# Mixture-of-experts feed-forward: gate and up products with the weight block stationary instead of the rows

## The diff under test

In gate and up a 128x128 block of the weights is now stationary and the 128 rows of x move. The result is h transposed, with hidden units on the partitions, so the down product can use it at once: the transposes of h, their PSUM banks and their copies are gone. The number of matmuls in gate and up rises from 24 per tile, of 512 or 384 columns, to 84 of 128 columns; each has its own weight load as before, and the computed address is now in the load instead of in the matmul. Down keeps its shapes; its output alternates between banks 4 and 5 instead of using bank 6 alone. A tile's first half of down now comes at the end of its own step, the second half in the next one.

```diff
-            def products(o, x_hi, x_lo, e, unit, start, n, first, last):
-                def w(v, half):
-                    return v[:, bass.ds(e * (2 * WEXP) + (2 * unit + half) * I + start, n)]
-                mm(o, x_hi, w(w_hi, 0), start=first, stop=False)
-                mm(o, x_hi, w(w_lo, 1), start=False, stop=False)
-                return mm(o, x_lo, w(w_hi, 0), start=False, stop=last)
+            def of_expert(v, e, unit, half, start, n):
+                return v[:, bass.ds(e * (2 * WEXP) + (2 * unit + half) * I + start, n)]
...
             def gate_up(t, e, h):
...
-                    for f in range(DC):
-                        last = products(bank[2 * h + m][:, 0:n], halves.bitcast(F16)[:, f * P:(f + 1) * P],
-                                        halves.bitcast(BF16)[:, D + f * P:D + (f + 1) * P],
-                                        e, f * 2 + m, c0 * P, n, f == 0, f == DC - 1)
+                    for c in range(c0, c1):
+                        o = bank[2 * h + m][:, (c - c0) * P:(c - c0 + 1) * P]
+                        for f in range(DC):
+                            hi = of_expert(w_hi, e, f * 2 + m, 0, c * P, P)
+                            lo = of_expert(w_lo, e, f * 2 + m, 1, c * P, P)
+                            tokens = slice(f * P, (f + 1) * P)
+                            mm(o, hi, x_hi[:, tokens], start=(f == 0), stop=False)
+                            mm(o, hi, x_lo[:, tokens], start=False, stop=False)
+                            last = mm(o, lo, x_hi[:, tokens], start=False, stop=(f == DC - 1))
                     last.then_inc(s_full, 1)
...
             def down(t, e, h):
...
+                        o = bank[4 + t.parity][:, done:done + part]
+                        w_up = of_expert(w_hi, e, 2 * DC + unit, 0, start, part)
+                        w_rest = of_expert(w_lo, e, 2 * DC + unit, 1, start, part)
+                        mm(o, hi, w_up, start=(c == 0), stop=False)
+                        mm(o, hi, w_rest, start=False, stop=False)
+                        last = mm(o, lo, w_up, start=False, stop=(c == IC - 1))
...
             def expert_step(t):
-                before_t = t.plus(-1)
                 e = expert_of(t)
                 pe.wait_ge(experts_ready, e + 1)
                 gate_up(t, e, 0)
                 if not t.is_first():
-                    e_b = expert_of(before_t)
-                    flip_h(before_t, 1)
-                    down(before_t, e_b, 0)
+                    before_t = t.plus(-1)
+                    down(before_t, expert_of(before_t), 1)
                 if not (isinstance(t.pair, int) and t.at() == NT - 1):
                     flip_in(t.plus(1))
                 gate_up(t, e, 1)
-                if not t.is_first():
-                    down(before_t, e_b, 1)
-                flip_h(t, 0)
+                down(t, e, 0)
```

More of the change, by code:

```diff
@@ L256, in adaln_moe @@
         hsp = [share(n) for n in width]
-        ht = [share(n) for n in width]
         yo = share(2 * D).rearrange("p (b d) -> p b d", b=2)
@@ L328, in adaln_moe @@
         lo_done = [sem(f"lo_done{h}") for h in range(2)]
-        ht_mm = [sem(f"ht_mm{h}") for h in range(2)]
-        ht_done = [sem(f"ht_done{h}") for h in range(2)]
-        y_mm = sem("y_mm")
+        d_mm = [sem(f"d_mm{h}") for h in range(2)]
         meta_step = sem("meta_step")
@@ L678, in round_h @@
                 if not t.is_first():
-                    act.wait_ge(ht_mm[h], t.at())
+                    act.wait_ge(d_mm[h], t.at())
                 nc.scalar.copy(hsp[h].bitcast(F16)[:, 0:n], hh[h]).then_inc(hi_done[h], 1)
@@ L1052, in rest_of_h @@
                                         ALU.subtract).then_inc(lo_done[h], 1)
-            def copy_ht(t, h):
-                dve.wait_ge(ht_mm[h], t.at(1, 1))
-                if not t.is_first():
-                    dve.wait_ge(y_mm, t.at())
-                nc.vector.tensor_copy(ht[h].bitcast(I32), bank[4 + h][:, 0:width[h]].bitcast(I32)).then_inc(ht_done[h], 1)
             def meta(t):
@@ L1071, in weigh @@
                 p = t.parity
-                dve.wait_ge(y_mm, t.at(1, 1))
+                dve.wait_ge(d_mm[1], t.at(1, 1))
                 dve.wait_ge(meta_step, t.at(2, 2))
-                nc.vector.tensor_scalar(yo[:, p, :], bank[6][:, 0:D], weight[:, p:p + 1], None, ALU.mult).then_inc(yo_done, 1)
+                nc.vector.tensor_scalar(yo[:, p, :], bank[4 + p][:, 0:D], weight[:, p:p + 1], None, ALU.mult).then_inc(yo_done, 1)
             def expert_step(t):
@@ L1080, in expert_step @@
                     rest_of_unit(u)
-                if not t.is_first():
-                    copy_ht(t.plus(-1), 1)
                 rest_of_h(t, 0)
@@ L1085, in expert_step @@
                     rest_of_unit(u)
+                if not t.is_first():
+                    weigh(t.plus(-1))
+                for u in units[2:3]:
+                    rest_of_unit(u)
                 if not (isinstance(t.pair, int) and t.at() == NT - 1):
                     rest_of_xs(t.plus(1))
-                for u in units[2:3]:
+                for u in units[3:4]:
                     rest_of_unit(u)
@@ L1091, in expert_step @@
                 hidden(t, 1)
[L1092 to L1096, removed]
                 for u in units[4:]:
                     rest_of_unit(u)
-                copy_ht(t, 0)
+                rest_of_h(t, 1)
                 for u in units:
@@ L1118, in _ @@
                 with dve.If(n == t + 1):
-                    copy_ht(Tile(t // 2, t % 2), 1)
                     weigh(Tile(t // 2, t % 2))
@@ L1283, in gate_up @@
                 c0, c1 = HALF[h]
-                n = (c1 - c0) * P
-                halves = xsp[:, t.parity]
+                x_hi = xsp[:, t.parity].bitcast(F16)
+                x_lo = xsp[:, t.parity].bitcast(BF16)[:, D:2 * D]
                 if h == 0:
@@ L1295, in gate_up, with down @@
                     last.then_inc(s_full, 1)
-            def flip_h(t, h):
+            def down(t, e, h):
                 c0, c1 = HALF[h]
+                n = c1 - c0
                 pe.wait_ge(hi_done[h], t.at(1, 1))
                 pe.wait_ge(lo_done[h], t.at(1, 1))
[L1301 to L1316, removed]
+                if h == 0 and not t.is_first(2):
+                    pe.wait_ge(yo_done, t.at(1, -1))
                 for c in range(c0, c1):
-                    hi = ht[h].bitcast(F16)[:, (c - c0) * P:(c - c0 + 1) * P]
-                    lo = ht[h].bitcast(BF16)[:, (n + c - c0) * P:(n + c - c0 + 1) * P]
+                    hi = hsp[h].bitcast(F16)[:, (c - c0) * P:(c - c0 + 1) * P]
+                    lo = hsp[h].bitcast(BF16)[:, (n + c - c0) * P:(n + c - c0 + 1) * P]
@@ L1324, in down @@
                         part = min(D - done, I - start)
-                        last = products(bank[6][:, done:done + part], hi, lo, e, 2 * DC + unit, start, part,
-                                        c == 0, c == IC - 1)
+                        o = bank[4 + t.parity][:, done:done + part]
[4 more added lines that the diff above has]
+                        last = mm(o, lo, w_up, start=False, stop=(c == IC - 1))
                         done += part
-                if h == 1:
-                    last.then_inc(y_mm, 1)
+                last.then_inc(d_mm[h], 1)
             def expert_step(t):
-                before_t = t.plus(-1)
                 e = expert_of(t)
@@ L1353, in _ @@
                     t = Tile(i // 2, i % 2)
[L1354 to L1357, removed]
+                    down(t, expert_of(t), 1)
 FIRST = 4
```

## The computation

```python
E, K, H, I = (8, 2, 256, 896)
probs = jax.nn.softmax(jnp.einsum('th,eh->te', x, w_gate), axis=-1)
topw, topi = jax.lax.top_k(probs, K)
topw = topw / jnp.sum(topw, axis=-1, keepdims=True)
comb = jnp.sum(jax.nn.one_hot(topi, E, dtype=x.dtype) * topw[..., None], axis=1)
g = jnp.einsum('th,eih->eti', x, w1)
u = jnp.einsum('th,eih->eti', x, w3)
h = jax.nn.silu(g) * u
out = jnp.einsum('eti,ehi->eth', h, w2)
y = jnp.einsum('te,eth->th', comb, out)
```

## Baseline

| | us |
|---|---|
| median of 3 runs | 503.89 |
| span of the profiled execution | 502.6 |
| PE (matmul) busy | 417.5, 3000 matmuls |
| PEld (weight load) busy | 301.7, 3036 loads |
| DVE (VectorE) busy | 317.8 |
| ACT (ScalarE) busy | 239.3 |
| POOL (GpSimd) busy | 167.9 |
| window 225 to 250: PE, DVE, ACT busy | 23.80, 23.34, 18.75 |
| window 350 to 400: PE, DVE, ACT busy | 49.69, 28.42, 21.17 |
| last gap of PE (before L1307) | 6.30 |

### Its profile

One profiled execution on the slowest core, in us unless ns is written; L12 is line 12 of the kernel. 1 busy time (PEld: TensorE's weight loads), 2 busy tenths in 40 slices (PEclk: granted clock), 3 DMA queues, 4 the chain that ended last, 5 costly groups with the idle time before them and its releaser, 6 DMA issues.

```text
span 502.6 us, 11618 instructions
## 1 busy us (share of the span) xinstructions
PE 417.5 (83%) x3000; PEld 301.7 (60%) x3036; DVE 317.8 (63%) x971; ACT 239.3 (48%) x490; POOL 167.9 (33%) x170
## 2 busy tenths in 40 slices
PE   5162899999997406899999999999999999999942
PEld 2031687877786303566666676676766767666631
DVE  1377578888873686999975556555565555655530
ACT  2121476677664427787754343443434434344320
POOL 2032348777753521354531212112121121211211
PEclk9766699999999557999999999999999999999986
DMA  8815367677667146621212122121221212212111
GB/s 236 260 65 209 84 218 258 252 258 251 228 224 284 40 116 232 241 33 31 31 32 31 33 35 38 31 31 32 36 36 31 31 32 36 36 31 34 33 25 14
DMA packets 24174, 52.72 MB, mean 105 GB/s; under 512 B 3851, under 2 KB 18972, under 8 KB 23656
## 3 DMA queue, kind: packets, MB, share of 16 engines
q1 hardware_dynamic: 15538, 38.70, 23.2%
q0 software_dynamic: 8032, 13.15, 13.0%
q10 hardware_dynamic: 576, 0.53, 0.3%
HBM read 42.10 MB, written 12.36 MB: 108 GB/s over the span
## 4 chain that ended last, share of the span: by engine, by line
PE 53%; issue 12%; POOL 10%; DVE 9%; DMA 8%; SPq 3%; ACT 2%; POOLq 0%; DVEq 0%; ACTq 0%
PE bank L1272 15%; PE bank L1270 14%; PE bank L1271 13%; DMA w_all<-in_x 5%; PE bank L1307 5%; POOL routed_rows L517 4%; DMA routed_rows<-both,slot 2%; POOL both L476 2%; DVE both L1051 2%; PE bank L1279 2%; PE bank L1194 1%; DVE w_all L978 1%; POOL q_ L481 1%; POOL r_y L481 1%; POOL pw_idx L473 1%
## 5 line engine op out<-in xcount | busy, mean ns | idle before, releaser
L1270 PE MATMUL bank<-w_all,both 128*128 x576 | 176.0, 309 | 4.2 <-DVE both L1038 2.8
L1272 PE MATMUL bank<-w_all,both 128*128 x576 | 174.0, 308 | 2.0 <-issue 0.2
L1271 PE MATMUL bank<-w_all,both 128*128 x541 | 162.5, 304 | 0.0
L538 POOL DMA_INDIRECT out_rows<-both,tok x36 | 55.9, 1553 | 205.0 <-DVE both L1074 195.8
L680 ACT CAST both<-both 128x512 f16<-128x512 f32 x72 | 40.7, 565 | 78.3 <-DVE both L1046 78.3
L1270 PEld LDWEIGHTS bank<-w_all,both 128*128 128x128 f16 x576 | 56.8, 99 | 31.2 <-issue 7.1
L1272 PEld LDWEIGHTS bank<-w_all,both 128*128 128x128 bf16 x576 | 56.8, 99 | 27.5 <-issue 0.7
L1271 PEld LDWEIGHTS bank<-w_all,both 128*128 128x128 f16 x576 | 56.7, 98 | 26.0 <-issue 0.8
L1046 DVE TENSOR_TENSOR both<-both,bank 128x512 f32<-128x512 f32 x72 | 44.6, 619 | 43.5 <-PE bank L1272 40.0
L673 ACT ACTIVATE both<-bank 128x512 f32<-128x512 f32 x72 | 38.9, 540 | 47.9 <-PE bank L1272 47.9
L1051 DVE TENSOR_TENSOR both<-both 128x512 bf16<-128x512 f32 x72 | 50.3, 699 | 8.3 <-ACT both L680 8.3
(11 more groups left out here) (155 smaller groups left out, 572.2 us busy)
## 6 DMA issues: line engine op xcount, KB each, us to landing
w_all<-in_w_exp SPq DMA_DIRECT2D x16, 1008.0 KB, 5.1
w_all<-in_w_exp SPq DMA_DIRECT2D x2, 2688.0 KB, 9.5
both<-routed_rows SPq DMA_DIRECT2D x37, 129.0 KB, 2.0
both<-in_x_t SPq DMA_DIRECT2D x16, 128.0 KB, 2.1
w_all<-in_w_in SPq DMA_DIRECT2D x1, 1536.0 KB, 17.9
w_all<-in_x SPq DMA_DIRECT2D x1, 1536.0 KB, 26.8
w_all<-in_c_w SPq DMA_DIRECT2D x1, 768.0 KB
routed_rows<-pad_rows SPq DMA_DIRECT2D x5, 129.0 KB, 3.6
```

Of the source, the lines that this page charges most:

```text
L538: nc.gpsimd.indirect_dma_start(out, bass.IndirectOffsetOnAxis(ap=tok[t.parity][:, 0:1], axis=0), yo[:, t.parity, :], None, compute_op=ALU. ...
L1270: mm(o, x_hi, w(w_hi, 0), start=first, stop=False)
L1271: mm(o, x_hi, w(w_lo, 1), start=False, stop=False)
L1272: return mm(o, x_lo, w(w_hi, 0), start=False, stop=last)
```

## On the chip

The edit cost 26.0% of the run time.

The kernel after takes 634.99 us (median of 4 runs, 634.17 to 635.70) against 503.61 us for the kernel before beside it: 1.260 times as long, 95% interval 1.256 to 1.263. The direction was forecast, the size was not: 131 us more instead of 56.

The account below looks back on a forecast made before the run. The prediction took TensorE as the bound, its instruction supply outweighing saved columns: about 9.6 us per tile against 7.85, 37 x 1.75 = 65 us more, less 4 at the end. It predicted 560 us, range 478 to 605.

Parts of the forecast that it names:

- The pace of a group: TensorE's instruction supply: 0.29 us per group of three, lowered to 0.23 to 0.27; 36 groups take 8.3 to 9.7 us per tile.
- The fixed costs: TensorE, each tile: an estimated 0.5 us for waits, the expert loads and the loop's branch, on top of the groups.
- The columns: TensorE: fourteen 128-column transposes go, 0.77 us per tile, 28 us over 37 tiles; by columns alone about 473 us.
- The end: After the last branch: only the second half of down is left, some 4 us less.
- The other side: TensorE's sequencer: 0.12 us steps belong to restarting after a wait, otherwise 0.055 us per pair; tiles 7 us, kernel about 475; chance 0.24.

## Review

### Why the prediction had the direction right and the size wrong

**The main cause.** The change made TensorE wait for its own instructions. Each group of three products needs two weight addresses computed from the expert number, at about 0.125 us each. Before, 16 groups per tile, with matmuls of 256 to 512 columns for the most part, hid them. After, 36 groups, 28 of them of 128-column matmuls, did not; and with the sequencer no longer ahead, the loads of the expert numbers came into view as well. The proof: with constant weight addresses in gate and up alone, everything else as in the changed kernel, it took 501.16 us instead of 634.99; with a third computed address per group it took 763.91; and constant addresses in the kernel before left it at 503.68 us against 503.48 (ratio 1.000).

**The pace of a group: the value right, in part by luck.** The prediction read 0.29 us per group of three from twelve steps between weight loads in the kernel before, where it took nothing but the sequencer to be at work, and lowered this to 0.23 to 0.27. The kernel after shows 0.254 (15 groups in 3.81 us). But the reading was wrong for eight of the twelve steps. Their matmuls have 256 columns, and the array itself spaces these by 0.11 us; only the last four steps have 128:

```profile
205.17 0.27 PE L1272 MATMUL bank<-w_all,both 128*128 x1
205.28 0.27 PE L1270 MATMUL bank<-w_all,both 128*128 x1
205.93 0.22 PE L1270 MATMUL bank<-w_all,both 128*128 x1
205.99 0.22 PE L1271 MATMUL bank<-w_all,both 128*128 x1
```

Those with 256 columns keep the same 0.11 us in the changed kernel with all addresses constant (loads at 360.70, 360.81 and 360.92 us there), where PE never waits. The one group of 128-column matmuls in the stretch takes 206.20 - 205.93 = 0.27 us, close to what came. The reason given for the lower value was false, too: that the upper half of a weight is now addressed once for two products. The counts of instructions fit two computed addresses per group in both kernels: constant addresses take 1152 = 36 x 16 x 2 instructions out of the kernel before and, in gate and up alone, 2016 = 36 x 28 x 2 out of the kernel after.

**The fixed costs: the step that failed.** The prediction added an estimated 0.5 us per tile for waits, expert loads and the loop's branch, from no row. Over two steps of the timeline (23.42 us between two loads at the same place), the stretches of weight loads take 8.91 us per tile for all 36 groups, within the forecast 8.3 to 9.7, and the two flips of x 0.22. The six gaps between the stretches take 2.58 us per tile (with the ordinary step of some 0.1 us between two loads in each), five times the 0.5. They are 1.50 and 1.10 us at the head of a step, where an expert number is loaded and every second time the loop branches, 1.11 and 0.89 at the second load, and 0.23 and 0.33 at the start of the first half of down. With the second load taken out the kernel took 610.15 us, 0.71 us less per step; how the gap at the head divides among load, waits and branch was not measured. In the kernel before, the sequencer is ahead and these costs do not show; once it sets the pace, it has no lead that could hide them. Over 36 tiles 2.1 us too little are 75 us, as much as the forecast missed by. That the two agree so well is chance, since smaller errors cancel. The forecast's own terms add up to 565 us and not 560, and the end came out some 10 us longer than forecast, which both add to the miss; the first tiles lose less than the steady ones, and the increase was counted for 37 tiles where only 34 distances between weighings and the end carry it, which both take from it.

**The columns: right, and worthless.** TensorE was said never to rest between 225 and 482 us before; it was busy for 253.48 of these 257 us, so time per tile was rightly taken as its time. The transposes were said to free 0.77 us per tile. With every expert address constant and no expert loads the changed kernel takes 7.21 us per tile against 7.85, 0.64 less, and 482.53 us in all, against some 473 to 475 that were named for this. The gain is real, but only where instructions come fast enough. The Trainium skill ("TensorE: Matmul & The Clock Gate", table at the top) states a queue of 64 instructions at TensorE. This fits what is seen with constant addresses in gate and up, where the computed addresses of the first half of down stay hidden behind a fast row; no run measured its depth.

**The end: wrong sign.** A shorter rest of down was to give back 4 us. The last two weighings are 623.80 - 606.85 = 16.95 us apart after, against 493.43 - 482.14 = 11.29 before. The idle stretch at the last branch grew from 6.30 to 10.42 us. It was 6.8 with no expert number at all and 11.7 with constant addresses in gate and up alone; what sets it was not found.

**The sum.** From the first weighing to the last but one there are 34 distances: 270.43 us before and 397.08 after, 126.7 more (3.73 each; in the first six, where weights are still being split, it is 3.1, in the steady ones 3.86). The last distance adds 5.7, the start gives back 1.9 and what follows the last weighing 0.4: the 130.0 us between the spans.

**The other side.** The prediction gave 24% to the case that the steps of 0.12 us belong to the restart after a wait. The kernel after refutes it: they stand at every new address, from the first to the last of a row of 16 groups.

### What to carry to other kernels

Before matmuls are made shorter or more numerous, find a spot in the trace where TensorE's queue has run dry, and read there how fast instructions arrive; compare that with the time of the columns. Take only matmuls so short that the array can't be what spaces them: here eight of twelve steps that were read were the array's. Count the computed addresses and the register loads per step, and price everything that the sequencer does, not only the part that the change multiplies: what was hidden by its lead is paid in full once the lead is gone. Where a choice by register is needed, few long matmuls per computed address are worth more than a transpose saved.

### What was not expected of the hardware

- One address computed from a register costs 0.12 to 0.13 us on TensorE's sequencer, more than two 128-column matmuls at the full clock (0.056 each); products that share the address come 0.02 us apart.
- A load of an expert number from SBUF into a register of TensorE, with what goes with it, costs 0.71 us when nothing hides it.
- About every fourth group in the kernel after is about 0.03 us longer (440.59 to 440.73 is 0.14, where 436.78 to 436.89 is 0.11). Its cause was not looked for.
- Weight loads and 128-column matmuls in alternation run for a whole window of 50 us with PE busy 50.00, at one pair per 0.056 us in gate and up.
